# An expert stage written out tile by tile: one weight transfer per tile, six homes for gathered rows, four piece banks

**Profile.** How to read it: one execution, slowest core, us unless ns; L and a number is a source line. 1 busy time by engine, 2 the same in 40 slices (tenths; PEclk the granted TensorE clock), 3 DMA queues, 4 the chain that set the end, 5 groups by cost and what they waited for, 6 DMA issues and landing times.

```text
span 410.2 us, 9222 instructions
## 1 busy us (share of the span) xinstructions
PE 332.7 (81%) x2322; PEld 293.4 (72%) x2322; DVE 274.6 (67%) x823; ACT 202.4 (49%) x502; POOL 224.5 (55%) x271
## 2 busy tenths in 40 slices
PE   3899996886998899989989999889418777778753
PEld 3899674556898898988879889888317556666533
DVE  5941899715878778888878687775026544757456
ACT  1542675465556566565565565654027046055044
POOL 2753019967666766666766454503734455456610
PEclk9855899999999999999999999999958897998967
DMA  9821004006577778777777778962211131131301
GB/s 234 272 63 40 2 3 127 2 18 203 151 227 213 189 236 207 208 229 195 228 204 198 225 217 220 190 141 60 51 32 27 32 96 33 26 96 38 96 20 51
DMA packets 43441, 52.30 MB, mean 128 GB/s; under 512 B 5184, under 2 KB 29632, under 8 KB 43424
## 3 DMA queue, kind: packets, MB, share of 16 engines
q1 hardware_dynamic: 38624, 42.27, 35.6%
q0 software_dynamic: 4800, 9.84, 11.4%
HBM read 42.26 MB, written 9.83 MB: 127 GB/s over the span
## 4 chain that ended last, share of the span: by engine, by line
PE 48%; issue 13%; DVE 11%; DMA 9%; another core or an unknown queue 9%; POOL 5%; ACT 3%; POOLq 0%; DVEq 0%; ACTq 0%; SPq 0%
DMA xs_sb<-xn_rows,idx_st 8%; PE bank L935 8%; PE bank L933 8%; PE bank L1059 7%; PE bank L934 6%; PE bank L1100 3%; PE bank L1033 3%; PE bank L952 3%; PE bank L1110 3%; PE bank L1132 2%; POOL sT L375 2%; PE bank L939 2%; POOL xs_sb L386 1%; PE bank L962 1%
## 5 line engine op out<-in xcount | busy, mean ns | idle before, releaser
L386 POOL DMA_INDIRECT xs_sb<-xn_rows,idx_st x86 | 83.8, 975 | 47.1 <-POOL idx_st L382 28.5
L419 POOL DMA_INDIRECT scratch<-slot_y,slot x64 | 63.0, 985 | 61.0 <-DVE acc L848 29.0
L933 PE MATMUL bank<-xsT_hi,e_hi 128*128 128x256 f32 x258 | 83.9, 325 | 11.2 <-ACT gate_sb L497 6.0
L497 ACT ACTIVATE gate_sb<-bank,eb 128x256 f32<-128x256 f32 x129 | 61.0, 473 | 63.4 <-PE bank L935 53.6
L767 DVE SCALAR_TENSOR_TENSOR sT<-bank,eb,gate_sb 128x256 f32<-128x256 f32 x129 | 62.1, 481 | 33.3 <-ACT gate_sb L497 25.7
L935 PE MATMUL bank<-xsT_hi,e_lo 128*128 128x256 f32 x258 | 72.6, 281 | 0.0
L934 PE MATMUL bank<-xsT_lo,e_hi 128*128 128x256 f32 x258 | 72.5, 281 | 0.0
L933 PEld LDWEIGHTS bank<-xsT_hi,e_hi 128*128 128x128 f32 x258 | 48.8, 189 | 16.7 <-ACT gate_sb L497 10.6
L934 PEld LDWEIGHTS bank<-xsT_lo,e_hi 128*128 128x128 f32 x258 | 49.0, 190 | 0.0
L935 PEld LDWEIGHTS bank<-xsT_hi,e_lo 128*128 128x128 f32 x258 | 48.5, 188 | 0.0
L549 ACT ACTIVATE gate_sb<-bank,bcol 128x512 f32<-128x512 f32 x16 | 10.8, 680 | 70.9 <-remote 45.4
(11 more groups left out here) (153 smaller groups left out, 711.6 us busy)
## 6 DMA issues: line engine op xcount, KB each, us to landing
scratch<-in_expert SPq DMA_DIRECT2D x22, 387.0 KB
e_first<-in_expert SPq DMA_DIRECT2D x22, 256.0 KB
slot_y<-ys_sb SPq DMA_DIRECT2D x43, 128.0 KB
sT<-in_expert SPq DMA_DIRECT2D x21, 256.0 KB
sT<-in_expert SPq DMA_DIRECT2D x11, 387.0 KB
cst<-in_expert SPq DMA_DIRECT2D x10, 387.0 KB
x_all<-in_x SPq DMA_DIRECT2D x4, 512.0 KB, 5.3
xn_rows<-acc SPq DMA_DIRECT2D x4, 512.0 KB, 4.0
```

Source lines behind the costliest of these rows:

```text
L386: nc.gpsimd.indirect_dma_start(xs_sb[:, u, s, :], None, xn_rows, bass.IndirectOffsetOnAxis(ap=idx_st[:, u, s:s + 1], axis=0)).then_inc(e_x ...
L419: nc.gpsimd.indirect_dma_start(y_st[:, b % 2, k, t, :], None, slot_y, bass.IndirectOffsetOnAxis(ap=slot[:, k, b * TPB + t:b * TPB + t + 1] ...
L497: nc.scalar.activation(egate[:, g, :], bank[4 + g][:, 0:SLOTS], ACT.Gelu, bias=eb1[:, u, CR + c:CR + c + 1]).then_inc(e_gate, 1)
L933: mm(dst, w_high, x_high, start=True, stop=False)
```

**Old kernel.**

| what | value |
|---|---|
| time, median of three runs | 368.96 us |
| the profiled execution, span | 410.2 us |
| its granted TensorE clock from 100 to 290 us | 1.00 |
| 140 to 180 us, in the expert stage: busy PE, DVE, ACT, POOL, of 40 us | 36.36, 33.66, 23.95, 26.92 us |
| same stretch: busy share of the 16 DMA engines, traffic | 0.77, 212 GB/s |
| chain that ended last: share that is the gathers' DMA `xs_sb<-xn_rows,idx_st` | 8% of the span |
| POOL `acc<-x_all,lnb_bs` and `v_all<-v_all,brow` (`prepare`), 128x256, mean of one | 787 and 862 ns |
| DVE `xsT_lo<-bank,xsT_hi` (`rows_low`), 128x256, mean of one | 417 ns |

**Task.**

```python
# 4096 tokens, D = 128, E = 12 experts, HR = 384
logits = (xf @ Wr + br) / TAU
top_val, top_idx = jax.lax.top_k(logits, 2)
top_w = jax.nn.softmax(top_val, axis=-1)
...
h = jnp.einsum('nd,edh->enh', xf, We1) + be1[:, None, :]      # 128 -> 768 = a | g
act = a * gelu(g)
yE = jnp.einsum('enh,ehd->end', act, We2) + be2[:, None, :]   # 384 -> 128
yr = jnp.einsum('end,ne->nd', yE, w)
```

**Modification.** The loops over tiles are written out, so that every tile has constants as its addresses and wait values. The two weight transfers of a tile (387 and 256 KB) become one of 643 KB, into one of four homes that hold up weights, biases, down weights and down bias together; a home is loaded again after the rows of its tile were written out by DVE. The up weights are split by one ACT instruction of 768 columns in place of three of 256, and the low part by one DVE instruction of 512 columns and one POOL instruction of 256. Gate half and other half of a piece share one bank, and four such banks take turns. Gathered rows have six homes, and POOL no longer copies the indices first. POOL's `prepare` work is done once per tile for the first 16 tiles, in place of once per two tiles for 32.

```diff
 SyncE
-            def load_first(t):
...
-                    sp.wait_ge(e_wlo, CR * (j - 1))
...
-                sp.dma_start(e1_sb[k], expert1_rows[rows, :]).then_inc(e_w1[k], 16)
-            def load_second(t):
...
-                    sp.wait_ge(e_yev, j - 1)
...
-                sp.dma_start(e2_sb[k], expert2_rows[rows, :]).then_inc(e_w2[k], 16)
+            def load_weights(j):
+                rows = ds(sp.value_load(owner[0:1, j:j + 1], min_val=0, max_val=E - 1) * P, P)
+                sp.dma_start(ew_sb[j % WEIGHT_RING], expert_rows[rows, :]).then_inc(e_w[j % WEIGHT_RING], 16)
...
+            for j in range(EXPERT_TILES):
+                sp.wait_ge(e_yev, j + 1)
+                store_rows(j)
+                if j + WEIGHT_RING < EXPERT_TILES:
+                    load_weights(j + WEIGHT_RING)
 POOL
-            def gather_rows(j, u):
-                pool.wait_ge(e_tr, j + 1)
-                nc.gpsimd.tensor_copy(idx_st[:, u, :], slot_token[:, ds(j * SUB, SUB)]).then_inc(e_idx, 1)
...
+            def gather_rows(j):
+                if j >= ROW_RING:
+                    pool.wait_ge(e_tr, j - ROW_RING + 1)
                 for s in range(SUB):
...
+            def weight_low_rest(j):
+                pool.wait_ge(e_whi, j + 1)
+                nc.gpsimd.tensor_tensor(e1_lo[:, j % 2, DVE_COLS:2 * HR], ew_sb[j % WEIGHT_RING][:, DVE_COLS:2 * HR],
+                                        e1_hi[:, j % 2, DVE_COLS:2 * HR].bitcast(fp32), ALU.subtract).then_inc(e_lo_pool, 1)
+            for j in range(ROW_RING):
+                gather_rows(j)
+            pool.wait_ge(b_evac, B_ITEMS + RING)
+            for j in range(EXPERT_TILES):
+                weight_low_rest(j)
+                if j + ROW_RING < EXPERT_TILES:
+                    gather_rows(j + ROW_RING)
+                if j < SIDE_PAIRS:
+                    prepare(j)
 ACT
+            def weight_high(j):
+                k = j % WEIGHT_RING
+                act.wait_ge(e_w[k], 16 * (j // WEIGHT_RING) + 16)
+                nc.scalar.activation(e1_hi[:, j % 2, :], ew_sb[k][:, 0:2 * HR], ACT.Copy).then_inc(e_whi, 1)
...
+            rows_high(0)
+            for j in range(EXPERT_TILES):
+                if j + 1 < EXPERT_TILES:
+                    weight_high(j + 1)
+                expert_gate(j, 0)
+                if j + 1 < EXPERT_TILES:
+                    rows_high(j + 1)
+                expert_gate(j, 1)
+                expert_gate(j, 2)
 DVE
+            weight_low(0)
+            rows_low(0)
+            for j in range(EXPERT_TILES):
+                if j >= 2:
+                    expert_rows(j - 2)
+                if j + 1 < EXPERT_TILES:
+                    weight_low(j + 1)
+                expert_act(j, 0)
+                if j + 1 < EXPERT_TILES:
+                    rows_low(j + 1)
+                expert_act(j, 1)
+                expert_act(j, 2)
+            expert_rows(EXPERT_TILES - 2)
+            expert_rows(EXPERT_TILES - 1)
 TensorE
-            def expert_up(t, c):
...
-                pe.wait_ge(e_wlo, m + 1 + RING * CR)
-                pe.wait_ge(e_gate, m + 1)
...
-                pe.wait_ge(e_act, m + 1)
+            def expert_up(j, c):
+                m, u = CR * j + c, j % 2
                 if c == 0:
+                    pe.wait_ge(e_lo, 2 * j + 2)
+                if c == CR - 1:
+                    pe.wait_ge(e_lo_pool, j + 1)
+                if m >= 3:
+                    pe.wait_ge(e_act, m - 2)
...
+            for j in range(EXPERT_TILES):
+                for c in range(CR):
+                    expert_up(j, c)
+                    if c == 0 and j + 1 < EXPERT_TILES:
+                        slot_transposes(j + 1)
+                    if j:
+                        expert_down(j - 1, c)
```

More of the change, by code:

```diff
@@ L42 @@
 PAIRS = BATCH // 2
-E_PAIRS = EXPERT_TILES // 2
 CHUNK = 8
@@ L50 @@
 WEIGHT_RING = 4
-E_TURNS = (EXPERT_TILES - 2) // WEIGHT_RING
+ROW_RING = 6
+UP_BANKS = (4, 5, 6, 7)
+DVE_COLS = 2 * (CR - 1) * P
 C_ID = 0
@@ L75, with block_kernel @@
 R_ALL = R_BS2 + D
-W1_ALL = 2 * HR + 2 * CR
-W2_ALL = CR * D + D
-def block_kernel(nc, x, w1, w2, ws1, ws2, expert1, expert2, wr, consts, bias_cols, bias_rows, out):
+W_BIAS = 2 * HR
+W_DOWN = W_BIAS + 2 * CR
+W_DBIAS = W_DOWN + CR * D
+W_ALL = W_DBIAS + D
+def block_kernel(nc, x, w1, w2, ws1, ws2, expert, wr, consts, bias_cols, bias_rows, out):
     fp32, fp32r, fp16 = mybir.dt.float32, mybir.dt.float32r, mybir.dt.float16
@@ L93, in block_kernel @@
     slot_y_tiled = slot_y.rearrange("(t p) d -> p t d", p=P)
-    expert1_rows = expert1.rearrange("e p h -> (e p) h")
-    expert2_rows = expert2.rearrange("e p h -> (e p) h")
+    expert_rows = expert.rearrange("e p h -> (e p) h")
     ctx = ExitStack()
@@ L156, in block_kernel @@
         slot = sb("slot", [P, TOP, TILES], u32)
-        ended = scratch[:, 2 * W1_ALL:2 * W1_ALL + EXPERT_TILES * E]
+        ended = scratch[:, ET:ET + EXPERT_TILES * E]
         owner_f = sb("owner_f", [P, EXPERT_TILES])
@@ L184, in block_kernel @@
         spare = sT[:, 1, :, :].rearrange("p t s -> p (t s)")
-        e1_sb = [scratch[:, 0:W1_ALL], scratch[:, W1_ALL:2 * W1_ALL], spare[:, 2 * W2_ALL:2 * W2_ALL + W1_ALL],
-                 cst[:, C_BEFORE:C_BEFORE + W1_ALL]]
+        w4_sb = sb("w4_sb", [P, W_ALL])
+        ew_sb = [scratch[:, 0:W_ALL], scratch[:, W_ALL:2 * W_ALL], spare[:, 0:W_ALL], w4_sb[:, :]]
         e1_hi, e1_lo = sb("e1_hi", [P, 2, 2 * HR], fp32r), sb("e1_lo", [P, 2, 2 * HR], fp32r)
[L188 to L192, removed]
+        xs_two = sb("xs_two", [P, 2, SUB, D])
+        xs_four = cst[:, C_BEFORE:C_BEFORE + 4 * SUB * D].rearrange("p (u s d) -> p u s d", u=4, s=SUB)
+        xs_sb = [xs_two[:, 0], xs_two[:, 1]] + [xs_four[:, u] for u in range(4)]
         xsT_hi, xsT_lo = sb("xsT_hi", [P, 2, SLOTS], fp32r), sb("xsT_lo", [P, 2, SLOTS], fp32r)
-        egate = gate_sb[:, :, 0:SLOTS]
+        egate = gate_sb[:, :, :].rearrange("p a (b s) -> p (a b) s", s=SLOTS)
         ys_sb = sb("ys_sb", [P, 2, SUB, D])
@@ L219, in block_kernel @@
         i_st, i_high, i_pool, i_mm, i_map = sems("i_st", "i_high", "i_pool", "i_mm", "i_map")
[L221 to L224, removed]
+        e_x = [sem(f"e_x{u}") for u in range(ROW_RING)]
+        e_st = sems("e_st0", "e_st1")
+        e_w = [sem(f"e_w{k}") for k in range(WEIGHT_RING)]
+        e_tr, e_xhi, e_whi, e_lo, e_lo_pool = sems("e_tr", "e_xhi", "e_whi", "e_lo", "e_lo_pool")
+        e_up, e_gate, e_act, e_y, e_yev = sems("e_up", "e_gate", "e_act", "e_y", "e_yev")
         e_side, wait_holder = sems("e_side", "wait_holder")
@@ L237, in block_kernel @@
         B_ITEMS, D_ITEMS = 3 * BATCH, CS * BATCH
-        def expert_tile(i, n):
-            return WEIGHT_RING * i + n, n % WEIGHT_RING, i + n // WEIGHT_RING, WEIGHT_RING // 2 * i + n // 2
         ROOT_STEPS = 11
@@ L253, in _ @@
         def _(sp):
-            for s in e_st:
-                sp.sem_inc(s, 16)
             for q in range(4):
@@ L275, in _ @@
                 sp.dma_start(xn_tiled[:, q * QT:(q + 1) * QT, :], xn_all[:, q * QT:(q + 1) * QT, :]).then_inc(kept, 16)
-            def owner_rows(j):
-                return ds(sp.value_load(owner[0:1, ds(j, 1)], min_val=0, max_val=E - 1) * P, P)
-            def load_first(t):
-                j, k, _, _ = t
-                rows = owner_rows(j)
-                if not (isinstance(j, int) and j < WEIGHT_RING):
-                    sp.wait_ge(e_wlo, CR * (j - 1))
-                    sp.sem_inc(wait_holder, 1)
-                sp.dma_start(e1_sb[k], expert1_rows[rows, :]).then_inc(e_w1[k], 16)
@@ L302, in _, with store_rows @@
+            def store_rows(j):
+                sp.dma_start(slot_y_tiled[:, j * SUB:(j + 1) * SUB, :], ys_sb[:, j % 2, :, :]).then_inc(e_st[j % 2], 16)
             sp.wait_ge(r_owner, 1)
             sp.wait_ge(r_slot, 1)
[L304 to L307, removed]
+            load_weights(0)
+            load_weights(1)
             sp.wait_ge(i_map, 1)
-            sp.wait_ge(e_x[0], 16 * SUB)
@@ L310, in _ @@
[L310 to L323, removed]
+            load_weights(2)
@@ L325, in store_sums @@
+            load_weights(3)
+            for j in range(EXPERT_TILES):
[3 more added lines that the diff above has]
+                    load_weights(j + WEIGHT_RING)
             def store_sums(b):
@@ L377, in _ @@
                     last.then_inc(i_pool, 1)
-            def gather_rows(j, u):
-                pool.wait_ge(e_tr, j + 1)
-                nc.gpsimd.tensor_copy(idx_st[:, u, :], slot_token[:, ds(j * SUB, SUB)]).then_inc(e_idx, 1)
-                pool.wait_ge(e_idx, j + 1)
-                pool.sem_inc(wait_holder, 1)
+            def gather_rows(j):
+                if j >= ROW_RING:
+                    pool.wait_ge(e_tr, j - ROW_RING + 1)
                 for s in range(SUB):
-                    nc.gpsimd.indirect_dma_start(xs_sb[:, u, s, :], None, xn_rows,
```

(169 more changed lines are left out.)

**Outcome.** New time over old: 1.0725, so slower.

The changed kernel takes 394.9 us (median of four runs, 392.25 to 397.07) against 368.87 us before (four runs): a ratio of 1.0725, 95% interval 1.0652 to 1.0798. It is slower. Some executions of a kernel are in a state that is over 1.5% longer than its fastest run, and the ratios are of the others. The profiled execution has a span of 390.4 us and a granted TensorE clock of 0.947 over the whole.

What follows compares the result with a forecast made beforehand. A weight-home loop of 10.3 us over two tiles was to set the pace: some 39 tiles times 0.79 us, 31 us more, less about 5 us from earlier gathers, gave 395 us; range 374 to 414 us.

Steps and rivals of the forecast that it cites:

- the loop: Weight home freed by DVE's row write, reloaded, split and used by PE: 10.3 us over two tiles, 5.15 a tile.
- the gain: Shorter waits for gathers and for the Gelu that frees a bank: 0.3 to 0.5 us a tile, some 15 us.
- the load landed: Loop term: landing of the 643 KB weight load, estimated at 4.2 us from 4.0 us for 512 KB.
- from store to next load: Loop term: the store and then the register load before the weight load, 1.75 us.
- the three products, the rows' low part and the row add: Loop terms on DVE: two products and row add about 1.4 us; one product and rows' low part 0.9.
- semaphores: Loop term: semaphores, 0.3 us in the sum over two tiles.
- Its work for a tile: POOL, first 16 tiles: two gathers of 0.975 us with gaps, 1.65 side work, about 0.75 low part; some 4.8 us.
- the weight loop: Loop over two tiles from a weight home's release through reload to the next release: 10.3 us, 5.15 a tile.
- an earlier start of the gathers: Start of the stage: gathers beginning sooner give back about 5 us.
- the steady state: Tile after tile in the stage: some 39 tiles times 0.79 us, 31 us more.
- six homes and four banks: Gathered rows and pieces: remove the gathers' round trip and the wait for a Gelu, 0.3 to 0.5 us a tile.
- TensorE's own work: PE's work for a tile, at PE busy 91% of the stage: at most about 4.0 us.

Runs made afterwards that it cites:

- both edits: Changed kernel with up columns asked for early and POOL's third of the low part back on DVE: 354.17, 356.89, 362.70 and 362.74 us.

**Why the prediction was right, and where it was not.**

**The main cause.** The kernel became slower because the weights of a tile, now one load, are asked for only after DVE has written the rows of the tile four before, and everything from that load to the row add which frees the next home is one loop over two tiles. In the trace one turn takes 9.91 us and the next 8.51, for two tiles in which TensorE itself needs 2 x 3.70 us. Asking for the up columns earlier, with nothing else changed than the load cut in two for it, took the last 23 intervals between stores from 4.58 to 3.77 us and the kernel from a ratio of 1.0725 to one of 1.0347 (379.05 us against 365.71). With the load cut in two but both parts still asked for late, it was 4.28 us and 1.0545. In the first 16 tiles the work of POOL, which got a third of the low part of the weights, two gathers and side work for every tile, was a second limit of 5.02 us. With that third moved back to DVE and the early request together, the kernel took 354.2 and 356.9 us in two runs and 362.7 in two others, below every run of before on that chip (365.42 to 369.6).

**Right: the loop, and that it outweighs the gain.** The forecast named this loop and summed it to 10.3 us over two tiles, 5.15 us a tile. Measured were 4.58 us a tile in the last 23 intervals, and 4.53 in the first 15 with POOL's side work spread over twice as many tiles. (With POOL's third on DVE it was 4.88, but there DVE's own low part is longer, 1.41 us in the chain.) The mechanism was right, its size 12 to 14% too large. In the two turns of 9.91 and 8.51 us the load landed after 5.30 and 3.91 us, for an estimate of 4.2, and all else took 4.6 us, for a sum of 6.1. Of that, from store to next load it was 1.15 us, not 1.75 (one interval of the old loop code; why it was longer is not shown); the high part 0.85, not 1.0; the low part 0.69, not 0.75; the three products, the rows' low part and the row add 1.86, not 2.3, as DVE starts them 0.33 to 0.40 us apart. For semaphores 0.3 us stood in the sum, which no row showed; the steps between engines in the chain are 0.02 us each.

**Mis-sized: POOL.** Its work for a tile was put at 4.8 us, "close behind" the weight loop. It was in front in the first 16 tiles: 5.02 us. Side work was cheaper than summed (1.43, not 1.65 us), but POOL's low part took 1.21 in place of 0.75. These are the trace's rows of POOL in the changed kernel, first with DVE idle, then beside DVE's low part:

```profile
96.24 0.73 POOL L370 TENSOR_TENSOR e_lo<-scratch,e_hi 128x256 fp32r<-128x256 f32 x1
...
144.99 1.26 POOL L370 TENSOR_TENSOR e_lo<-sT,e_hi 128x256 fp32r<-128x256 f32 x1
```

```profile
144.84 0.82 DVE L706 TENSOR_TENSOR e_lo<-w_sb,e_hi 128x512 fp32r<-128x512 f32 x1 [1.23 <-ACT e_hi L451]
```

In these rows, splitting one subtraction between two engines that start at the same moment made the smaller part 0.53 us longer. The Trainium skill, "GPSIMD Engine Reference", section "1. Specifications", says that POOL shares its interfaces to SBUF with VectorE and contends with DVE instructions that have two SBUF inputs; DVE's low part is of that kind, and the trace agrees (1.26 against 0.73 us).

**Wrong: the start.** The forecast gave back 5 us for an earlier start of the gathers. The first store came 5.3 us later instead (24.0 us after the token list, before 18.7). POOL now issues twelve gathers, 1.25 us apart, before its first low part, and TensorE stands still for it in the changed kernel's timeline:

```profile
91.97 0.41 PE L882 MATMUL bank<-xsT_hi,e_lo 128*128 128x256 f32 x1
97.03 0.58 PE L880 MATMUL bank<-xsT_hi,e_hi 128*128 128x256 f32 x1 [4.65 <-POOL e_lo L370]
```

With POOL's third of the low part on DVE the first store was back at 18.7 us, and with the early load as well at 16.3. The step that failed: the order of POOL's own work was read for the steady state and not for the first tile.

**Right: what the change frees.** The forecast put six homes and four banks at 0.3 to 0.5 us a tile. With POOL's third on DVE and the early request, a tile took 3.87 us in the first 15 intervals and 4.05 in the last 23, against 4.37 and 4.30 before: 0.50 and 0.25 us less. Most single intervals are 3.70 us, which is TensorE's own work, put at no more than 4.0. How much of this comes from the homes, from the banks or from the written-out code, no run separates. In the changed kernel the gain had nowhere to show.

**The total was right by cancelling.** Forecast: 31 us in the steady state less 5 at the start. The traces show 5.3 us at the start, 15 x 0.55 = 8.3 us to the 16th store, 23 x 0.28 = 6.4 us to the 39th, 0.7 us to the last store, and about 2.3 us behind it. (For the last, the 38.1 us of waits on an unknown queue in the profiled execution before are left out, since its span of 410.2 us is that much above the timed runs; it is an estimate.) That is 23 us; the medians differ by 26.0. The moment at which the token list is ready is left out: it was 85.1 us before and 80.4 after, and lies between 80.0 and 85.1 in all seven profiles, whatever the edit.

**What to carry to other kernels.**

When two transfers are merged into one, the merged buffer is free only when its last reader is done, so the part that is needed first inherits the latest release; sum the loop from request to release and divide it by the tiles it spans before counting the saved issue. When two resources have loops of nearly the same length, removing one looks worthless (2 us here) until the other is gone (32 to 37 us together). Look at the order of each engine's work too: here ACT waited 3.02 us for the next tile's load while this tile's Gelu, whose input was coming ready, stood behind it. Before giving another engine a slice of work, look at what it has in its queue ahead of the first slice, and whether it runs beside an instruction that slows it.

**What was not expected of the hardware.**

The granted TensorE clock fell at the start of the stage in the changed kernel. The view by windows (columns as above) from 90 to 100 us, first of the changed kernel, then of the one with both edits, whose token list is ready at nearly the same time:

```profile
90.00:100.00 10.00, 5.35 (x26) 5.06 (x25) 2.24 (x6) 2.50 (x6) 8.18 (x9) 0.50 0.19 47
```

```profile
90.00:100.00 10.00, 9.64 (x83) 9.65 (x84) 6.93 (x15) 6.39 (x14) 7.85 (x9) 1.00 0.33 88
```

A granted clock of 0.50 is the level of 1.2 GHz. Before it, TensorE had run a few fillers (matmuls on zeros) between waits of 0.7 and 2.1 us; in the kernel with both edits, which kept the full clock, the same waits were 0.7 and 0.6 us. Matmuls of 256 columns then followed each other after 0.21 us instead of 0.12. The twelve behind the wait for POOL make 1.1 us of the start's loss, an estimate from these rows; the ones ahead of that wait cost nothing, since TensorE had to wait for POOL anyway.

Landing of a weight load of 643 KB varies from 3.9 to 5.6 us along the chain of the changed kernel. The runs do not show what makes the difference.
